# Where the experts' units stand between the steps of two attention passes

**Profile.** The page is one execution under the profiler, slowest core; times in us unless marked ns, Lnnn a source line. Parts: engine busy times, 40 slices in busy tenths (PEclk is TensorE's granted clock), DMA queues, the critical chain, the costliest instruction groups (busy, mean ns, idle before and its releaser), DMA issues.

```text
span 1307.9 us, 26930 instructions
## 1 busy us (share of the span) xinstructions
PE 1063.2 (81%) x11554; PEld 867.9 (66%) x11629; DVE 693.9 (53%) x1985; ACT 552.9 (42%) x878; POOL 119.7 (9%) x125
## 2 busy tenths in 40 slices
PE   6767869797788978889787887879788897887778
PEld 5645857476675867658575676748676586756656
DVE  2543267535756256653675347662575535753564
ACT  4332243255442644335533563426444265333432
POOL 7110010001100020100101011000201002000100
PEclk9888789899998978989898997989898898887989
DMA  6100010000100000000100001000010000000000
GB/s 162 33 2 2 2 33 1 9 2 10 33 9 1 3 27 15 9 2 2 41 1 9 2 10 34 9 1 3 11 32 9 2 3 9 1 9 2 10 1 17
DMA packets 28408, 18.54 MB, mean 14 GB/s; under 512 B 7393, under 2 KB 26882, under 8 KB 28290
## 3 DMA queue, kind: packets, MB, share of 16 engines
q1 hardware_dynamic: 26402, 12.35, 3.6%
q0 software_dynamic: 1280, 4.20, 1.1%
q10 hardware_dynamic: 608, 0.27, 0.1%
HBM read 12.62 MB, written 4.19 MB: 13 GB/s over the span
## 4 chain that ended last, share of the span: by engine, by line
PE 61%; DVE 24%; ACT 9%; issue 3%; POOL 2%; POOLq 0%; DVEq 0%; another core or an unknown queue 0%
PE banks L532 8%; PE banks L719 5%; PE banks L658 5%; DVE mx L1325 5%; PE banks L521 4%; PE banks L675 4%; PE banks L522 4%; PE banks L523 4%; PE banks L489 3%; PE banks L563 3%; PE banks L628 3%; ACT KQ L967 3%; PE banks L650 2%; DVE sil L1273 2%; PE banks L770 2%
## 5 line engine op out<-in xcount | busy, mean ns | idle before, releaser
L1273 DVE SCALAR_TENSOR_TENSOR sil<-banks,b,sil 128x512 f32<-128x512 f32 x128 | 96.0, 750 | 335.6 <-ACT sil L946 301.2
L532 PE MATMUL banks<-w,hT 128*128 128x128 f32 x1152 | 159.6, 284 | 11.4 <-DVE hT L1280 6.1
L946 ACT ACTIVATE sil<-banks,b 128x512 f32<-128x512 f32 x144 | 99.8, 693 | 160.6 <-PE banks L523 157.9
L532 PEld LDWEIGHTS banks<-w,hT 128*128 128x128 f32 x1152 | 158.4, 200 | 10.8 <-DVE hT L1280 7.0
L489 PE MATMUL banks<-ident,xn 128*128 128x128 f32 x192 | 42.6, 382 | 104.2 <-DVE xn L1182 60.7
L1325 DVE TENSOR_REDUCE mx<-banks 128x8 f32<-128x512 f32 x128 | 79.5, 683 | 53.6 <-PE banks L628 53.6
L489 PEld LDWEIGHTS banks<-ident,xn 128*128 128x128 f32 x192 | 32.5, 198 | 109.6 <-DVE xn L1182 62.1
L1002 ACT ACTIVATE PXUT<-banks 128x512 f32<-128x512 f32 x128 | 66.1, 603 | 61.3 <-PE banks L658 61.3
L1280 DVE TENSOR_TENSOR hT<-sil,banks 128x512 f32<-128x512 f32 x128 | 87.9, 687 | 4.4
L521 PE MATMUL banks<-xnT3l,w1h 128*128 128x512 f32 x144 | 80.5, 559 | 10.5 <-ACT sil L946 10.5
L939 ACT COPY M<-banks 128x512 f32<-128x512 f32 x80 | 47.2, 590 | 88.9 <-PE banks L719 63.5
(11 more groups left out here) (204 smaller groups left out, 2062.7 us busy)
## 6 DMA issues: line engine op xcount, KB each, us to landing
xin<-in_x SPq DMA_DIRECT2D x8, 512.0 KB, 4.5
cin<-in_ctx SPq DMA_DIRECT2D x8, 512.0 KB, 5.7
out_x<-xr POOLq DMA_DIRECT2D x16, 256.0 KB, 2.8
KQ<-in_L_attn_Wqkv SPq DMA_DIRECT2D x3, 512.0 KB, 5.4
KQ<-in_L_ffn_We SPq DMA_DIRECT2D x2, 512.0 KB, 4.3
KQ<-in_L_attn_Wo SPq DMA_DIRECT2D x1, 512.0 KB, 8.2
w<-in_L_ffn_We SPq DMA_DIRECT2D x1, 512.0 KB
KQ<-in_L_ffn_ws SPq DMA_DIRECT2D x2, 64.0 KB, 4.4
```

What stands on the lines that cost most here:

```text
L532: mm(ps(e, name)[:, P * t:P * t + P], hT[:, k % 2, P * t:P * t + P], w2[:, pair[k], :], start=(n == 0 and t == 0), stop=False, skip_group_ ...
L946: nc.scalar.activation(sil[:, k % 2, :], ps(e, f"H1_{k}")[:], ACT.Silu, bias=b1[:, pair[k]:pair[k] + 1]).then_inc(sil_ready, 1)
L1273: V.scalar_tensor_tensor(sil[:, k % 2, :], ps(e, f"H3_{k}")[:], b3[:, p:p + 1], sil[:, k % 2, :], ALU.add, ALU.mult).then_inc(hid_ready, 1)
```

**Timings so far.**

- median of 3 runs: 1310.8 us (1309.99 to 1311.05)
- the profiled execution's own time: 1309.68 us
- its span in the profile: 1307.9 us
- mean granted TensorE clock: 0.899
- TensorE matmuls busy: 1063.2 us (81%), 11554 instructions
- TensorE weight loads busy: 867.9 us (66%)
- VectorE busy: 693.9 us (53%)
- ScalarE busy: 552.9 us (42%)
- GpSimd busy: 119.7 us (9%)
- chain that ended last, by engine: TensorE 61%, VectorE 24%, ScalarE 9%, issue 3%

**Computes.**

```python
x = x + agent_attention(layernorm(x), Wqkv, Wo, bo)      # 16 heads of 64, 8 pooled agent queries each
x = x + cross_attention(layernorm(x), ctx, Wq, Wk, Wv, Wo)   # 16 heads of 8, causal mask, softmax
x = x + moe(layernorm(x))    # 16 experts of 64, softmax gate, best 2 of 4 groups, best 2 experts, 2 shared experts

def cross_attention(...):
    scores = einsum('bhqd,bhkd->bhqk', Q, K) / sqrt(8) + causal
    return einsum('bhqk,bhkd->bhqd', softmax(scores), V) @ Wo.T

def moe(xf):
    weights, idx = gate(xf)
    combine = (one_hot(idx, 16) * weights[..., None]).sum(1)
    h = silu(einsum('td,edi->tei', xf, We1) + be1) * (einsum('td,edi->tei', xf, We3) + be3)
    y = einsum('te,ted->td', combine, einsum('tei,eid->ted', h, We2) + be2)
    z = (silu(xf @ ws1 + bs1) * (xf @ ws3 + bs3)) @ ws2 + bs2
    return y + z
```

**Change tried.** No computation is added or removed. The places of the units, the order of the attention's steps around them, and with them the order of the bank ring change in the lists of TensorE, ScalarE and VectorE. One buffer, the turned first probabilities (`p1T`), gets a second half, and the semaphore counts of the turned weights follow the new order. Cut to its core:

```diff
 # order of the ring of four banks (attention_tiles)
-        add(e, "xnT3_1")
         add(g, "s1_0", "s1_1", "s2_0")
-        add(e, "combS_0", "gate_1")
-        add(g, ..., "p1T_0", "p2T_0", "PX_0", "PX_1", "p1T_1", "p2T_1", "PX_2", "PX_3")
+        add(e, "xnT3_1", "combS_0", "gate_1")
+        add(g, ..., "p1T_0", "p2T_0", "p1T_1", "p2T_1", "PX_0", "PX_1", "PX_2", "PX_3")
...
 # TensorE, both(e, g)
-                if e is not None:
-                    turn_3(e, 1)
-                if g is not None:
                     scores_1(g, 0)
                     scores_1(g, 1)
                     scores_2(g, 0)
                 if e is not None:
+                    turn_3(e, 1)
                     turn_weights(e, 0)
                 unit(e, 1)
...
                 unit(e, 3)
                 if g is not None:
                     turn_probs(g, 0)
+                    turn_probs(g, 1)
                 unit(e, 4)
                 if g is not None:
                     pool_tokens(g, 0)
-                    turn_probs(g, 1)
+                    pool_tokens(g, 1)
                 unit(e, 5)
+                agent_values(g)
+                unit(e, 6)
+                turn_values(g)
+                unit(e, 7)
+                agent_out(g)
+                unit(e, 8)
+                unit(e, 9)
+                turn_weights(e, 1)
-                pool_tokens(g, 1)
-                turn_weights(e, 1)
-                unit(e, 6)
-                agent_values(g)
-                unit(e, 7)
-                turn_values(g)
-                unit(e, 8)
-                agent_out(g)
-                unit(e, 9)
...
-                unit(e, 12)
+                if nxt is not None:
+                    front_ctx(nxt)
                 if g is not None:
                     pe.wait_ge(Kx_ready, 2 * g + 2)
-                    scores(g, 0)
-                    scores(g, 1)
-                unit(e, 13)
-                if g is not None:
-                    scores(g, 2)
-                    scores(g, 3)
-                    if nxt is not None:
-                        front_ctx(nxt)
-                        front_xn(nxt)
+                for u in range(UX):
+                    unit(e, 12 + u)
+                    if g is not None:
+                        scores(g, u)
+                if g is None:
+                    unit(e, 16)
+                else:
                     turn_shifts(g)
                     pe.wait_ge(V_ready, 4 * g + 4)
-                for u in range(UX):
-                    if g is not None:
+                    for u in range(UX):
                         scores_T(g, u)
-                    unit(e, 14 + u)
-                    if g is not None:
                         if u:
                             turn_O(g, u - 1)
+                        if nxt is not None and u:
+                            front_M(nxt, MOMENTS[u])      # (0, 1, 2), (3, 4, 5), (6, 7)
+                        elif nxt is not None:
+                            front_xn(nxt)
+                        if u == 0:
+                            unit(e, 16)
                         values(g, u)
-                    if u == UX - 1:
-                        if e is not None:
-                            down_to(e, UNITS - 1)
-                        if g is not None:
-                            turn_3(g, 0)
-                    if nxt is not None:
-                        front_M(nxt, (2 * u, 2 * u + 1))
-                    if g is not None and u:
-                        project(g, u - 1)
+                        if u:
+                            project(g, u - 1)
+                    turn_3(g, 0)
+                unit(e, 17)
                 if g is not None:
                     gate_scores(g, 0)
                     turn_O(g, UX - 1)
+                if e is not None:
+                    down_to(e, UNITS - 1)
+                if g is not None:
                     project(g, UX - 1)
...
 # VectorE, both(e, g)
                 hidden(e, 2)
-                if e is not None:
-                    gate_groups(e, 1)
                 if g is not None:
                     normalise_2(g, 0)
                 hidden(e, 3)
                 normalise_2(g, 1); sums_1(g, 0); sums_1(g, 1)
+                gate_groups(e, 1)
-                gate_best(e, 1, 0)
                 hidden(e, 4)
+                gate_best(e, 1, 0)
...
-                hidden(e, 8)
+                gate_weights(e, 1)       # after hidden(e, 7)
                 if g is not None:
                     add_agent(g)
                     norm_a(xr[g % 2])
-                hidden(e, 9)
+                hidden(e, 8)
+                apply_a(xr[g % 2], 2 * g + 2, lambda: hidden(e, 9))
                 result(e, 0)
-                apply_a(xr[g % 2], 2 * g + 2, lambda: hidden(e, 10))
+                hidden(e, 10)
                 hidden(e, 11)
...
-                result(e, 1)
+                hidden(e, 17)
                 if g is not None:
                     gate_shift(g, 0)
+                result(e, 1)
+                    gate_groups(g, 0)
                     add_x(g, UX - 1)
                     norm_e(g, 1)
-                    gate_groups(g, 0)
                     gate_best(g, 0, 0)
```

More of the change, by code:

```diff
@@ L59, in decoder_block @@
     PERIODS = [(None, 0)] + [(e, e + 1) for e in range(GROUPS - 1)] + [(GROUPS - 1, None)]
+    MOMENTS = [(), (0, 1, 2), (3, 4, 5), (6, 7)]
     def attention_tiles(e, g):
@@ L72, in attention_tiles @@
         add(g, *[f"V_{k}" for k in range(4)])
-        add(e, "xnT3_1")
         add(g, "s1_0", "s1_1", "s2_0")
-        add(e, "combS_0", "gate_1")
-        add(g, "s1_2", "s1_3", "s2_1", "p1T_0", "p2T_0", "PX_0", "PX_1", "p1T_1", "p2T_1", "PX_2", "PX_3")
+        add(e, "xnT3_1", "combS_0", "gate_1")
+        add(g, "s1_2", "s1_3", "s2_1", "p1T_0", "p2T_0", "p1T_1", "p2T_1", "PX_0", "PX_1", "PX_2", "PX_3")
+        add(g, *[f"UT_{k}" for k in range(4)], *[f"U_{k}" for k in range(4)], "Ya_0", "Ya_1")
         add(e, "combS_1")
[L78 to L81, removed]
+        add(g, "KT_0", "KT_1", "xnT2_0", "xnT2_1", "QT_0", "QT_1")
+        add(n, "ctxT_0", "ctxT_1")
+        add(g, *[f"S_{k}" for k in range(XS)], "mT")
         for u in range(UX):
@@ L85, in attention_tiles @@
                 add(g, f"OT_{u - 1}")
+                add(n, *[f"M_{k}" for k in MOMENTS[u]])
+            else:
+                add(n, "xnT1_0", "xnT1_1")
             add(g, f"O_{u}")
-            if u == UX - 1:
-                add(g, "xnT3_0")
-            add(n, f"M_{2 * u}", f"M_{2 * u + 1}")
             if u:
                 add(g, f"Yx_{u - 1}")
-        add(g, "gate_0", f"OT_{UX - 1}", f"Yx_{UX - 1}")
+        add(g, "xnT3_0", "gate_0", f"OT_{UX - 1}", f"Yx_{UX - 1}")
         return tiles
@@ L178, in decoder_block @@
         r2 = sb("r2", [P, QT * H])
-        p1T = sb("p1T", [P, QT, HI])
+        p1T = sb("p1T", [P, Q, QT, HI])
         PXUT = sb("PXUT", [P, 2, GB, HI])
@@ L505, in weight @@
                 if k in (1, EP + 2):
-                    pe.wait_ge(combT_ready, 4 * e + c + 1)
+                    pe.wait_ge(combT_ready, 4 * e + 3 * c + 1)
                 mm(ps(e, name)[:], spread[:, pair[k], :, :], combsT[:, CH * c:CH * c + CH], start=True,
@@ L534, in down_to @@
                 if n == EP:
-                    pe.wait_ge(combT_ready, 4 * e + 3 + c)
+                    pe.wait_ge(combT_ready, 4 * e + 2 + c)
                     for t in range(4):
@@ L602, in pool_tokens @@
                         rr = slice(64 * r, 64 * r + 64)
-                        last = mm(ps(g, name)[:, P * t:P * t + P], xn[rr, 4 * q + t, :], p1T[rr, t, :],
+                        last = mm(ps(g, name)[:, P * t:P * t + P], xn[rr, 4 * q + t, :], p1T[rr, q, t, :],
                                   start=True, stop=True)
@@ L950, in probs_moved @@
                 wait_full(act, g, f"p1T_{q}")
[L951 removed]
+                cp(p1T[:, q], ps(g, f"p1T_{q}")[:].rearrange("p (t h) -> p t h", h=HI)).then_inc(p1T_ready, 1)
                 moved(g, f"p2T_{q}", p2T[:, 512 * q:512 * q + 512], p2T_ready)
@@ L1059, in both @@
                     probs_moved(g, 0)
+                    probs_moved(g, 1)
                 silu(e, 4)
@@ L1062, in both @@
                     PX_moved(g, 0)
-                    probs_moved(g, 1)
+                    PX_moved(g, 1)
                 silu(e, 5)
-                if g is not None:
-                    PX_moved(g, 1)
-                if e is not None:
-                    weights_moved(e, 1)
-                silu(e, 6)
                 if g is not None:
@@ L1074, in both @@
                               UT_ready, ps(g, f"UT_{n}")[:].rearrange("p (h b i) -> p h b i", b=GB, i=POOL))
-                for k in range(7, 10):
+                for k in range(6, 10):
                     silu(e, k)
@@ L1080, in both @@
                               ps(e, f"combT_{n}")[0:2 * E, :])
+                    weights_moved(e, 1)
                 if g is not None:
@@ L1093, in both @@
```

(69 more changed lines are left out.)

9 lines of the change are left out of this document (3 added, 6 removed).

**Effect.** Run time went down by 4.1%.

The changed kernel takes 1256.15 us (median of 4 runs, 1255.65 to 1257.22) against 1310.68 us before: ratio 0.9586, 95% interval 0.9569 to 0.9602. That is 54.5 us less, in the range forecast (1250 to 1300), though 17 us under its middle.

A forecast was written before the change was run, and what follows sets the result against it. TensorE, busy 81% of the span, was taken to bound the steady part. Per period 10.4 us off less 3 and 2 gave 5.4, times seven 38: 1310.8 - 38 = 1273 us, range 1250 to 1300.

The forecast's parts named there:

- The wait for the third normalisation: Second turn of the third normalisation, waiting 7.6 us a period: three score groups go ahead of it, 3.7 us off.
- The wait for the second normalised turn: Second normalised turn, waiting 4.8 us a period: its tokens no longer pass a unit behind the keys' moves, 3 off.
- The wait of the turned probabilities: Turn of the probabilities, waiting 3.1 us a period behind the gate's groups, which move later: 2.4 us off.
- The first pass with the turn of the shifts: Units cover the first pass's 3.7 us wait for maxima; the shifts' turn loses two front transposes: 1.3 us off a period.
- The exponentials' waits in the second pass: Second pass, steps without units: values wait 1.12 us for the exponentials; three or four such steps add 3 us a period.
- The clock: Second pass without units: granted clock 0.63 against 1.00 with units; adds 2 us a period net of dips vanishing elsewhere.
- The strongest way to the other side: Second pass at lower clock every step, some 8 us a period, waits only shifting: near 1315 us; chance of slower 0.09.

**Why the prediction was right in direction and range, and too small.**

The change makes the kernel 54.5 us faster (1310.7 to 1256.2 us); 38 us were forecast, with a range of 1250 to 1300 us. The main cause is in the first half of the periods: TensorE waited there for chains of VectorE and ScalarE, and the new order takes out part of those waits. The part of a middle period up to the queries of the cross attention went from 76.8 to 68.3 us. With the rest of the period, the two passes and the tail, put back to the old order the kernel took 1245.9 us, so the new order of the first half alone is worth 65 us. With the new passes and tail alone it took 1324.1 us, 13.7 us slower than before: that half of the change cost time.

The sum had two errors that partly cancel. It took 10.4 - 3 = 7.4 us of idle time off each of seven periods, 52 us, and put 14 us of lower clock against it. Measured are 37.6 us of idle time gone and 15.8 us of matmul time gone, where the same matmuls ran at the full clock for longer. The idle time was forecast 14 us too large and the clock 30 us too low, so that the result fell in the range is in part luck.

Term by term, per period (totals of TensorE's waits divided by eight):

- The wait for the third normalisation: forecast 3.7 us less, measured (60.7 - 33.2) / 8 = 3.4. With the turn put back ahead of the three score groups the wait was 52.8 us, so 19.6 of 27.5 us are their cover. With only the passes and the tail in the new order it was 52.8 us as well, so the other 7.9 us come from there.
- The wait for the second normalised turn: forecast 3, measured (43.3 - 10.4) / 8 = 4.1 less 1.0 that came back as a wait for unit 10's SiLU. The reason given was right: the second half of the tokens stood behind unit 10's products, these behind a SiLU, and this behind 4.73 us of moves of the keys. With VectorE's order around this normalisation put back alone the kernel took 1286.2 us and the wait was 42.4 us. This one move is worth 30 us, of which some 18 are waits in sum and the rest clock.
- The wait of the turned probabilities: forecast 2.4, measured (24.6 - 19.9) / 8 = 0.6. This term was mis-sized. The forecast counted only the gate's groups that move away from ahead of it; with them put back alone the kernel took 1290.7 us and the wait was 41.7 us. It left out that the turns for both halves of the tokens now stand together, so the second waits for sums that VectorE does behind unit 3's products. With these sums ahead of the products the wait was 11.0 us.
- The first pass with the turn of the shifts: forecast 1.3. Measured: the maxima's waits from 29.2 + 6.1 to 3.0 us, the turn's from 6.5 to 30.5, (41.8 - 33.5) / 8 = 1.0. Right, and with the right reason: the units cover the maxima and the turn lost its cover.
- The exponentials' waits in the second pass: forecast 3 more, measured from 7.6 to 24.7 us, 2.1 a period. The forecast took a step to wait 1.12 us, as in the period without experts; in a middle period it waits 0.67 or 0.76.
- Not in the forecast: waits for the addition of the cross attention (5.0 us) and other small ones, 1 us a period.
- The clock: forecast as 2 us a period against the change. This is the step that failed: the term has the wrong sign. The clock of the second pass fell (0.97 to 0.85 in the last stage of a middle period), but the stages ahead of it rose (0.94 to 1.00 and 0.87 to 1.00), and the same matmuls took 128.0 - 126.3 = 1.8 us less in a middle period. The dips that vanish with the waits were named, but taken as smaller than the new one. The reason was wrong too: the forecast laid the low clock to steps without units, and it came from the wait ahead of the pass, as the next paragraphs show.

The sum was also taken seven times. The middle periods differed by more than 5.4 us: from the second period's first values to the last's, six periods, 920.3 us became 877.4, 7.2 us each, and the last shared period and what follows it gave 10.1 us.

The strongest way to the other side, that the second pass falls to the low clock in every step, did not come. In a middle period the first 13 us of the pass have a clock of 0.50 (3.69 us for 64 score matmuls), but from the second step on, also without units, the same matmuls take 2.01 us, the full level. Here the 3.82 us wait at the turn of the shifts, ahead of the pass, brings the low clock: with 16 useless matmuls put into this wait in each of seven groups, and nothing else changed, the kernel took 1230.6 us, 25.6 us less, and the rows behind the wait ran at the full level. In the kernel before, the one turn that waits 3.77 us has slow matmuls behind it and the seven that wait 0.55 us or less have not. The Trainium skill, on the page "TensorE: Matmul & The Clock Gate", section "HAM oscillation — how this bites in real kernels", tells of the same thing in a matmul kernel that waits for DMA: every wait between its bursts throws the clock back, and what comes next runs cold. By that rule the matmuls behind the wait run at the low clock. The runs here agree for this wait (3.69 against 2.01 us for the same 64 matmuls); they also have two stages at the low clock without such a wait, told below.

So the place of unit 16 inside the first step was not the best one. Ahead of the turn of the shifts it covers the wait: 1216.6 us, 39.6 us less. The waits at the turn fell by 18.9 us, those in front of the values rose by 4.4, and most of the rest is the clock (0.85 to 0.96 in the last stage; matmul time 17.7 us less for the same work). With the experts' second result behind the gate's groups and the second softmax's sums ahead of unit 3's products besides, the kernel took 1203.5 us; with useless matmuls in the wait for the third normalisation too, 1191.2 us, the best of all, 9.1% under the kernel before.

What stays open: why one period of that last kernel, with no wait over 1.14 us at the turn, ran its last stage at 0.76 (57.26 us, against 46.58 for the same instructions two periods on), and one period of the kernel without the added matmuls at 0.81. A long wait brought the low level wherever it stood ahead of the second pass, but it is not the only thing that does. Open too is how the 34.5 us of the gate's groups divide: the wait grew by 21.8 us and the matmuls' time by up to 21.2. The moves are not independent either: undone one by one, the three of the first half cost 13.5, 30 and 34.5 us, 78 in sum, where the whole half is worth 65.

**What to carry to other kernels.**

When a wait on TensorE is to be filled, look first at what stands behind what in the other engines' lists: one half of a normalisation moved ahead of one unit's products was worth 30 us. Spend the units where the longest single wait is, not evenly over the short ones, because here a wait of 3.8 us was paid twice, once as idle time and once as low clock in the matmuls behind it. Cut a large reordering at a point where both orders have done the same work, and compare the two halves: here one half gained and the other lost, and leaving the second out was already faster than the whole change.

**What the runs showed of the hardware.**

- Adding work made the kernel faster: 16 fp32 matmuls of 128x128x128 per period (3.84 us) in a wait of 3.8 us took 25.6 us off seven periods, by the granted clock of what follows (64 score matmuls in the step behind the wait took 3.69 us without and 2.01 us with them).
- The clock alone can lengthen a stage by over a fifth: the same instructions took 46.58 us at a granted clock of 1.00 in one period and 57.26 us at 0.76 in another period of the same execution, with no wait over 1.14 us ahead of it.
- The clock scatters the time of one and the same kernel. The one with the new first half and the old passes took 1238.9 to 1254.0 us in six runs, with mean granted clocks of 0.916 and 0.904 at the two ends, while the changed kernel stayed within 1.6 us. An effect of a few microseconds is not to be read from such a pair without the waits.
- A change of a wait and the change of the time differ: 19.6 us more of the third normalisation's wait cost 13.5 us, 18.9 us less at the turn of the shifts gave 39.6 us, and 20.6 us more of waits for the maxima cost 38.5 us.
